# Gate scores and routing inside the attention loop, and the scatter ahead of the residual transfer

### Which function is being tuned?

```python
xn = layernorm(x)                                   # (8, 1024, 256)
# attention block: window of 64, 16 heads of 16
a  = sliding_window_attn(xn, Wq, bq, Wk, bk, Wv, bv, Wo, bo)
h  = layer_norm(a + xn, g1, b1)
f  = gelu(h @ W1 + c1) @ W2 + c2                    # W1: 256 x 1024
att = layer_norm(f + h, g2, b2)
# experts: one of 8 for each row
scores = einsum('bsh,eh->bse', xn, gate_w)
onehot = one_hot(argmax(scores, -1), 8)
ffn = xn + einsum('bsef,bse->bsf', einsum('bsh,efh->bsef', xn, expert_w), onehot)
out = x + att + ffn
```

### What does the change do?

The gate's weights leave the v product and get a product of their own, `gate`, at step 16 of the attention loop; VectorE adds its two halves from PSUM (`gate_out`) in place of ScalarE's copies. `one_hot` moves to step 17, `ranks` to step 20 and the routing to steps 21 and 23 of the same loop. `ranks` gets another PSUM bank, and the first q and k products take the two banks in another order. In GpSimd's order `send(b + 1)` now stands ahead of `residual_attn(b + 1)`.

```diff
+    GATE_AT, RANKS_AT = XT_AT + 2, 20
-        QB, VB = MB, SB
+        QB, VB = [MB[1], MB[0], *[MB[u % 2] for u in range(2, 8)]], SB
+        def rank_bank(b):
+            return MB[1] if b else OB[0]
 # gpsimd, turn
                 if not last:
+                    send(b + 1)
                     residual_attn(b + 1)
-                    send(b + 1)
 # vector
+            def gate_out(b):
+                dve.wait_ge(gate_ps.sem, gate_ps.at(b, 1))
+                nc.vector.tensor_reduce(sc[:, :, :], MB[0][:, 0:T * 2 * E].rearrange("p (t w e) -> p t e w", w=2, e=E),
+                                        AX.X, ALU.add).then_inc(sc_ev.sem, 1)
 # vector, d_stage
                 if not last:
-                    one_hot(b + 1)
                     maxima(b + 1, 0)
...
-                    if u == 1 and not last:
-                        routing_tiles(b + 1)
-                    if u == 2 and not last:
-                        routing_positions(b + 1)
-                    if u == 3 and not last:
-                        routing_experts(b + 1)
 # vector, turn
-                    if k == LEAD:
+                    if k == GATE_AT:
                         keep_positions(b)
...
+                        if k == GATE_AT:
+                            gate_out(b + 1)
+                        if k == GATE_AT + 1:
+                            one_hot(b + 1)
+                        if k == RANKS_AT + 1:
+                            routing_tiles(b + 1)
+                            routing_positions(b + 1)
+                        if k == RANKS_AT + 3:
+                            routing_experts(b + 1)
 # scalar, v_out
-                nc.scalar.activation(sc[:, t, :], VB[t % 2][:, D:D + E], ACT.Copy).then_inc(sc_ev.sem, 1)
 # tensor, qk_third
                 if part == 0:
-                    if u >= 2:
-                        pe.wait_ge(qk_lo.sem, qk_lo.at(b, u - 1))
+                    if u == 0:
+                        pe.wait_ge(xT_l.sem, xT_l.at(b, 4))
+                    elif u == 1:
+                        pe.wait_ge(sc_ev.sem, sc_ev.at(b, 1))
+                    elif u == 3 and b:
+                        pe.wait_ge(route.sem, route.at(b, 6))
                     else:
-                        pe.wait_ge(xT_l.sem, xT_l.at(b, 3 + u))
+                        pe.wait_ge(qk_lo.sem, qk_lo.at(b, 1 if u == 3 else max(2, u - 1)))
 # tensor
+            def gate(b):
+                pe.wait_ge(xT_l.sem, xT_l.at(b, 4))
+                for t in range(T):
+                    s = slice(t * P, t * P + P)
+                    both = MB[0][:, 2 * E * t:2 * E * t + 2 * E]
+                    for c in range(DC):
+                        nc.tensor.matmul(both, tr_h[:, c, s], wg[:, c].rearrange("p w e -> p (w e)"), start=c == 0, stop=False)
+                    for c in range(DC):
+                        mm = nc.tensor.matmul(both[:, 0:E], tr_l[:, c, s], wg[:, c, 0], start=False, stop=c == DC - 1)
+                mm.then_inc(gate_ps.sem, 1)
 # tensor, v_tile
-                mm = triple(VB[t % 2][:, 0:D + E], ..., [wvg_h[:, c] for c in range(DC)], [wvg_l[:, c] for c in range(DC)], True, True)
+                mm = triple(VB[t % 2][:, 0:D], ..., [wv_h[:, c] for c in range(DC)], [wv_l[:, c] for c in range(DC)], True, True)
 # tensor, ranks
                 if not first:
-                    pe.wait_ge(r1.sem, r1.at(b - 1, T))
+                    pe.wait_ge(qk_lo.sem, qk_lo.at(b, 1))
 # tensor, w2_part
-                    elif not last:
-                        pe.wait_ge(route.sem, route.at(b + 1, 6))
 # tensor, d_stage
                     if u == 1:
-                        if not last:
-                            ranks(b + 1)
 # tensor, turn
+                    if k == GATE_AT and not last:
+                        gate(b + 1)
+                    if k == RANKS_AT and not last:
+                        ranks(b + 1)
```

More of the change, by code:

```diff
@@ L70, in build @@
     QK_AT = 17
+    GATE_AT, RANKS_AT = XT_AT + 2, 20
     RES_AT = XN_AT + T
     assert RES_AT < XT_AT and XT_AT + 2 < QK_AT
+    assert (QK_AT - RANKS_AT - 1) * 24 // (QK_AT - STEPS) in range(6, 9)
     WIN = 3 * W
@@ L117, in build @@
         wqk_h, wqk_l = sb("wqk_h", [P, DC, 2 * D], F16), sb("wqk_l", [P, DC, 2 * D], F16)
-        wvg_h, wvg_l = sb("wvg_h", [P, DC, D + E], F16), sb("wvg_l", [P, DC, D + E], F16)
+        wv_h, wv_l = sb("wv_h", [P, DC, D], F16), sb("wv_l", [P, DC, D], F16)
+        wg = sb("wg", [P, DC, 2, E], F16)
         wo = sb("wo", [P, DC, D], F32)
@@ L213, in build @@
         qk_ps, qk_hi, qk_lo = count("qk_ps", 8), count("qk_hi", 8), count("qk_lo", 8)
-        v_ps, v_ev, sc_ev = count("v_ps", T), count("v_ev", T), count("sc_ev", T)
+        v_ps, v_ev = count("v_ps", T), count("v_ev", T)
+        gate_ps, sc_ev = count("gate_ps", 1), count("sc_ev", 1)
         onehot = count("onehot", 6)
@@ L608, in weights_a @@
                 for c in range(DC):
-                    low(wvg_h[:, c], wvg_l[:, c], SVG[:, c], 2 * DC + c + 1)
+                    low(wv_h[:, c], wv_l[:, c], SVG[:, c, 0:D], 2 * DC + c + 1)
+                for c in range(DC):
+                    low(wg[:, c, 0], wg[:, c, 1], SVG[:, c, D:D + E], 3 * DC + c + 1)
                 assert done == N_PREP_A
@@ L625, in weights_b @@
                 for c in range(DC):
-                    low(ex_h[:, c], ex_l[:, c], SEX[c], 3 * DC + c + 1)
+                    low(ex_h[:, c], ex_l[:, c], SEX[c], 4 * DC + c + 1)
                 assert done == N_PREP_EX
             def weights_c(t):
-                low(w2_h[:, t], w2_l[:, t], SW2[:, t], 4 * DC + 1)
+                low(w2_h[:, t], w2_l[:, t], SW2[:, t], 5 * DC + 1)
                 c, w = t // TH, F // TH
                 f = slice(t % TH * w, t % TH * w + w)
-                low(w1_h[:, c, f], w1_l[:, c, f], SW1[:, c, f], 4 * DC + 2 + c)
+                low(w1_h[:, c, f], w1_l[:, c, f], SW1[:, c, f], 5 * DC + 2 + c)
             def weights_d():
@@ L683, in qk_low @@
                 s = slice(hf * HALF, hf * HALF + HALF)
-                nc.vector.scalar_tensor_tensor(out=qk_l[:, o, s], in0=QB[u % 2][:, :], scalar=bqk[:, o:o + 1],
+                nc.vector.scalar_tensor_tensor(out=qk_l[:, o, s], in0=QB[u][:, :], scalar=bqk[:, o:o + 1],
                                                in1=qk_h[:, o, s], op0=ALU.add, op1=ALU.subtract).then_inc(qk_lo.sem, 1)
@@ L689, in qk_high @@
                 dve.wait_ge(qk_ps.sem, qk_ps.at(b, u + 1))
-                nc.vector.tensor_scalar(qk_h[:, o, hf * HALF:hf * HALF + HALF], QB[u % 2][:, :], bqk[:, o:o + 1], None,
+                nc.vector.tensor_scalar(qk_h[:, o, hf * HALF:hf * HALF + HALF], QB[u][:, :], bqk[:, o:o + 1], None,
                                         ALU.add).then_inc(qk_hi.sem, 1)
+            def gate_out(b):
+                dve.wait_ge(gate_ps.sem, gate_ps.at(b, 1))
+                nc.vector.tensor_reduce(sc[:, :, :], MB[0][:, 0:T * 2 * E].rearrange("p (t w e) -> p t e w", w=2, e=E),
+                                        AX.X, ALU.add).then_inc(sc_ev.sem, 1)
             def one_hot(b):
-                dve.wait_ge(sc_ev.sem, sc_ev.at(b, T))
+                dve.wait_ge(sc_ev.sem, sc_ev.at(b, 1))
                 nc.vector.tensor_reduce(mx8[:, 0, :], sc[:, :, :], AX.X, ALU.max).then_inc(onehot.sem, 1)
@@ L709, in one_hot, with ranked @@
                 nc.vector.tensor_copy(oh16[:, 0:T, :], oh[:, :, :]).then_inc(onehot.sem, 1)
-            ranked = OB[0][:, 0:(T + 1) * E].rearrange("p (t e) -> p t e", e=E)
+            def ranked(b):
+                return rank_bank(b)[:, 0:(T + 1) * E].rearrange("p (t e) -> p t e", e=E)
             def routing_tiles(b):
                 dve.wait_ge(rank_ps.sem, rank_ps.at(b, 1))
-                nc.vector.tensor_tensor(cnt, ranked[:, T, :].unsqueeze(2).broadcast_to([P, E, E]),
+                nc.vector.tensor_tensor(cnt, ranked(b)[:, T, :].unsqueeze(2).broadcast_to([P, E, E]),
                                              full[:, :].unsqueeze(1).broadcast_to([P, E, E]), ALU.is_gt).then_inc(route.sem, 1)
@@ L731, in routing_positions @@
                 nc.vector.scalar_tensor_tensor(out=oh2[:, 0:T, :], in0=tiles[:, 2:3, :].broadcast_to([P, T, E]), scalar=float(P),
-                                                    in1=ranked[:, 0:T, :], op0=ALU.mult, op1=ALU.add).then_inc(route.sem, 1)
+                                                    in1=ranked(b)[:, 0:T, :], op0=ALU.mult, op1=ALU.add).then_inc(route.sem, 1)
                 dve.wait_ge(route.sem, route.at(b, 6))
@@ L941, in _ @@
                 xn_low(0, u)
+            gate_out(0)
             for u in range(8):
@@ L980, in weights_a @@
                 for c in range(DC):
-                    high(wvg_h[:, c], SVG[:, c])
+                    high(wv_h[:, c], SVG[:, c, 0:D])
+                for c in range(DC):
+                    high(wg[:, c, 0], SVG[:, c, D:D + E])
             def weights_b():
@@ L1020, in qk_high @@
                 act.wait_ge(qk_ps.sem, qk_ps.at(b, u + 1))
```

(17 more changed lines are left out.)

### What did one profiled run look like?

How to read it: one execution, slowest core, us unless ns; L and a number is a source line. 1 busy time by engine, 2 the same in 40 slices (tenths; PEclk the granted TensorE clock), 3 DMA queues, 4 the chain that set the end, 5 groups by cost and what they waited for, 6 DMA issues and landing times.

```text
span 1331.8 us, 32163 instructions
## 1 busy us (share of the span) xinstructions
PE 1149.3 (86%) x11726; PEld 677.5 (51%) x11726; DVE 896.8 (67%) x2105; ACT 728.1 (55%) x1498; POOL 674.6 (51%) x856
## 2 busy tenths in 40 slices
PE   0636898899979998899989999899988999899887
PEld 0323446564637536474546536385465745375346
DVE  8564657676677757676677756677576766776455
ACT  1222776448563675538564585627764485635771
POOL 5410574527751575507743476506745177424861
PEclk9957999999999999999999999899999999999999
DMA  8594288234943369234973259333872349513010
GB/s 274 128 225 159 86 175 182 86 103 138 226 128 102 122 135 211 66 122 132 205 144 108 84 138 238 87 113 113 175 180 77 103 133 226 144 58 104 11 24 32
DMA packets 126230, 176.43 MB, mean 132 GB/s; under 512 B 11104, under 2 KB 95968, under 8 KB 122976
## 3 DMA queue, kind: packets, MB, share of 16 engines
q1 hardware_dynamic: 103168, 132.43, 34.6%
q0 software_dynamic: 22912, 41.95, 17.1%
HBM read 82.85 MB, written 85.07 MB: 126 GB/s over the span
## 4 chain that ended last, share of the span: by engine, by line
PE 58%; ACT 11%; DVE 7%; issue 7%; POOL 5%; DMA 2%; another core or an unknown queue 1%; SPq 0%; POOLq 0%; DVEq 0%; ACTq 0%
PE bank L1387 8%; PE bank L1273 7%; PE bank L1172 5%; PE bank L1173 5%; PE bank L1175 5%; PE bank L1265 4%; PE bank L1481 4%; PE bank L1478 3%; PE bank L1477 3%; DVE m_sb L763 3%; ACT pool L995 2%; ACT pool L1054 2%; ACT bank L1109 2%; PE bank L1240 2%; PE bank L1204 2%
## 5 line engine op out<-in xcount | busy, mean ns | idle before, releaser
L1054 ACT ACTIVATE pool<-bank 128x512 f32<-128x512 f32 x512 | 279.0, 599 | 91.1 <-PE bank L1273 88.9
L763 DVE TENSOR_REDUCE m_sb<-bank 128x2 f32<-128x384 f32 x512 | 259.6, 551 | 87.5 <-PE bank L1281 68.0
L500 POOL TENSOR_SCALAR_AFFINE_SELECT pool<-pool 128x512 f32<-128x512 f32 x256 | 190.7, 746 | 127.0 <-ACT pool L1054 87.5
L438 POOL TENSOR_TENSOR rs<-ve,neghalf 128x1 f32<-128x1 f32 x64 | 36.7, 574 | 309.9 <-DVE ve L840 257.7
L1387 PE MATMUL bank<-pool,v_a 128*32 128x256 f32 (+2 forms) x2560 | 156.0, 336 | 12.7 <-POOL pool L505 9.3
L1265 PE MATMUL bank<-k_s,q_s 48*64 48x192 f16 x2048 | 95.7, 262 | 78.5 <-DVE m_sb L763 65.6
L1040 ACT ACTIVATE xn<-bank 128x256 f32<-128x256 f32 x120 | 46.0, 383 | 190.4 <-PE bank L1175 174.1
L1273 PE MATMUL bank<-q_s,k_s 128*128 128x256 f16 (+1 forms) x1024 | 138.7, 275 | 10.7 <-ACT pool L1054 6.0
L855 DVE TENSOR_TENSOR pool<-bank,pool 128x512 f16<-128x512 f32 x128 | 88.1, 689 | 71.1 <-ACT pool L1068 60.1
L505 POOL TENSOR_SCALAR_AFFINE_SELECT pool<-pool 128x512 f32<-128x512 f32 x200 | 130.2, 651 | 0.0
L1109 ACT ACTIVATE bank<-bank,c1c 128x512 f32<-128x512 f32 x128 | 84.8, 662 | 80.6 <-PE bank L1175 41.0
(11 more groups left out here) (174 smaller groups left out, 2446.2 us busy)
## 6 DMA issues: line engine op xcount, KB each, us to landing
pair_dram<-pool SPq DMA_DIRECT2D x96, 256.0 KB
xn<-xs_dram SPq DMA_DIRECT2D x40, 384.0 KB, 3.7
ys_dram<-xn SPq DMA_DIRECT2D x120, 128.0 KB, 1.8
q_s<-pair_dram SPq DMA_DIRECT2D x32, 384.0 KB
k_s<-pair_dram SPq DMA_DIRECT2D x32, 384.0 KB
x_sb<-in_L_attn_x SPq DMA_DIRECT2D x8, 1024.0 KB, 7.3
res_dram<-in_L_attn_x SPq DMA_DIRECT2D x8, 1024.0 KB, 7.3
res_dram<-xn POOLq DMA_DIRECT2D x8, 1024.0 KB, 7.7
```

The costliest lines, as they stand in the source:

```text
L500: nc.gpsimd.affine_select(out=p, in_=p, compare_op=ALU.is_ge, fill=0.0, base=0, pattern=[[0, 4], [1, 2 * W]], channel_multiplier=-1).then_ ...
L763: nc.vector.tensor_reduce(m_sb[:, 4 * g + par:4 * g + 4:2, t], max_bank(j, par)[:, 0:2 * WIN].rearrange("p (h c) -> p h c", h=2), AX.X, AL ...
L1054: nc.scalar.activation(prob[:, (k + 2) % 3, par::2, :], score_bank(k, par)[:, :].rearrange("p (h q) -> p h q", h=2), ACT.Exp, scale=EXP_SC ...
```

### How long did it take before?

| | before |
|---|---|
| median of three runs | 1331.26 us |
| profiled execution, own time | 1333.58 us |
| its span in the trace | 1331.8 us |
| granted TensorE clock, mean | 0.966 |
| TensorE busy | 1149.3 us (86%) |
| VectorE busy | 896.8 us (67%) |
| ScalarE busy | 728.1 us (55%) |
| GpSimd busy | 674.6 us (51%) |

### Faster or slower?

Change in run time: +1.3%.

The changed kernel took 1349.31 us, the median of ten runs (1344.71 to 1355.95), beside 1333.1 us for ten of the kernel before: a ratio of 1.0126, with a 95% interval of 1.0105 to 1.0146. That is 16 us slower, less than 2% but clear of the noise; forecast were 1306 us and at most 1338 us.

A forecast was written before the change was run, and what follows sets the result against it. The prediction took TensorE to set the pace in the attention loop, with slack and one hole in the MLP. Hole, small operations and loop price summed as 1331 - 35 - 7 + 17 = 1306 us, range 1286 to 1338 us.

The forecast's parts named there:

- that the hole in the MLP would go once the scatters end before the gelu that stalls: In the MLP: scatters started some 10 us sooner remove most of the hole, 5 us in each of seven turns, 35 us.
- the scatters stall ScalarE or VectorE wherever they run: Strongest way to slower, wherever scatters run: only the price stays, about 1340 us; chance of slower as a whole 0.20.
- The small operations that leave the MLP: In the MLP: the routing's eighteen small VectorE operations leave, saving 1 us each turn, 7 us.
- The price of the gate products and ranks in the loop: In the attention loop: 32 gate products, ranks and a short wait for transposed input cost 2.5 us, 17 us in seven turns.
- That the residual transfer is in time behind the scatters: Behind the scatters: the residual transfer lands later but should still be in before the sorted rows are wanted; no cost given.

### Why was the prediction wrong?

**The step that failed: that the hole in the MLP would go once the scatters end before the gelu that stalls.** The hole is the time in each of seven turns, ahead of the tenth gelu, in which ScalarE, VectorE and TensorE stand idle together. Its going was worth 35 us in the sum, 5 us a turn. Its cause and its size were named rightly: with the scatters left out, the kernel before took 0.9725 of its time, 37 us less, and ScalarE's 4.5 us of idle were gone. But the hole isn't tied to that gelu. It is tied to the scatters, and moving them 12 us earlier moved it from the tenth gelu to the fourth. Without the scatters the MLP was 4.8 us shorter in the old kernel and 3.8 us in the new one, so the move gave back 1.0 us a turn in place of 5. This was the prediction's own way to slower, "the scatters stall ScalarE or VectorE wherever they run", priced at 1340 us, 9 us below the measured time, with a chance of 0.20 for slower as a whole. The row that could have told it was at hand: idle time that ends with the scatters says that they hold something up, and nothing in it says that they hold up only what stood beside them.

**The small operations that leave the MLP** (the routing's on VectorE) were priced at 1 us a turn. With the scatters left out of both kernels the MLP is 79.1 us and 78.3 us long: 0.8 us, about right.

**The price of the gate products and ranks in the loop** was put at 2.5 us a turn, and the loop is 3.4 us longer. The gate's products took 0.9 us (1.1 us by the run that left seven eighths of them out) where 1.5 to 2 were forecast, its wait for the transposed input 0.93 us, and the ranks 0.3 us: 2.1 us, a little below the forecast sum. What was missed, a term that the prediction put at nothing, is the bank order. It stands in the diff, it makes the third of the eight q and k units wait until VectorE has emptied the second, and it costs 1.33 us of TensorE in each loop. Put alone into the kernel before it made that 1.0117 times as long (1.0062 to 1.0172), with 1.5 us a turn in the loop. The prediction had no term for the start of the kernel either, ahead of the first turn. It is 5.7 us longer in this pair of traces and 3.3 us by the means over all the traces, of which waits of the bank order are 2.1 us.

**That the residual transfer is in time behind the scatters** was right: the sorted rows' load starts at 554.99 us, in a turn in which TensorE first takes them up at 569.3, and with the old order of the two transfers the kernel was not faster (1.0173 beside 1.0126).

So the main cause of the measured loss is this: the attention loop, where TensorE was already full, got 3.4 us longer in each turn, 1.3 to 1.5 of them by the bank order, and the MLP gave back only 1.8, since the hole of the scatters moved with them. That the hole was the missing gain is shown by a change that leaves nothing out: the eight scatters in two groups of four took the changed kernel from 1.0126 to 0.9907 of the time before. That is still short of the 0.981 that the forecast of 1306 us comes to: with the hole gone, the dearer loop and start take about half of the forecast gain.

### What carries over to other kernels?

When an idle stretch ends together with some transfer, first leave the transfer out, or split it, and only then move it: moved to a stretch that is just as tight, it takes its hole along. Work put into a loop where one engine is full costs its waits as well as its products, and a changed order of buffers has to be read like a new wait: who emptied this bank last, and how long ago. The smallest change found here was to give the scatters a pause in the middle, which took 2.2% off the changed kernel. It wasn't tried on the kernel before, where leaving the scatters out gave the shortest time of all runs (0.9725) and no reordering has to be paid for.

### What did the runs show of the hardware?

While the eight scatters run, TensorE's semaphore updates come late. This is from the recorded updates of the two kernels, in the same third turns (times in us; the matmul's end is the profile's):

```
                                   matmul shown ended   its update recorded   last scatter landed
before, scores beside the 9th unit       542.0                 546.3                 547.8
before, 10th unit of the MLP             543.4                 547.8                 547.8
after, scores behind the 3rd unit        544.5                 548.3                 548.4
after, 4th unit of the MLP               545.9                 548.4                 548.4
```

Without scatters no update of TensorE in this stretch of either kernel is recorded more than 0.15 us behind the shown end. With them, in the two turns of the table, the updates recorded in the first 5.7 us from the first scatter's start were at most 0.9 us late (records that are missing left out), and those behind them came with one of the scatters' landings, the latest with the last. The other turns of the kernel before show the same: in all seven the update of the tenth unit is 4.3 to 4.4 us late. VectorE's updates were not held: one is recorded 0.01 us behind its operation (545.1 us) while TensorE's stood still. With two groups of 5.1 us, no gap of this kind is left: updates 7.5 to 10.2 us behind the first scatter's start, which had been up to 3.9 us late, are on time in all seven turns. Whether the updates are held up or the products themselves end late, these records can't tell apart, and why it grows to several us only after some four scatters stays open; other group sizes weren't tried. The Trainium skill, in Perfetto Trace Analysis, section "Summary: the profiler window per engine type", says that TensorE's reported window ends at an estimated end and hides how the semaphore update propagates. By that row of the page the shown end is no proof of the signal, and this case's trace agrees, with 4.4 us between the two at the tenth unit.

The profile puts the idle time of the hole down to "remote" or to a matmul that had ended 2.5 us before (gelu at 548.47, matmul ended at 545.9), and not to the scatters. The plain sign is that ScalarE and VectorE start again within half a microsecond of a landing: at 548.47 and 548.82 us in the changed kernel, where the last scatter landed at 548.4.

A gate product of 16 or 8 columns starts 26 ns behind the one before (32 from 639.46 to 640.3 us), and leaving 28 out shortened the loop by 1.1 us, 41 ns each; the difference was not followed up.
